# Products that nobody reads on TensorE, between the last out-projection and the first expert

### What does this kernel compute?

```python
x = x + mixer(layernorm(x), ...)          # in-projection, conv, chunked scan, gate, out-projection
h = layernorm(x)
probs = softmax(h @ gate_w.T)             # 12 experts
rw, sel = top_k(probs, 2); rw = rw / rw.sum(-1)
# per expert: the first 427 tokens of its list (position by a running count)
#   xs = h[tok]; y = silu(xs @ w1.T * (xs @ w3.T)) @ w2.T; out[tok] += y * weight
out = x + moe(h)
```

### What was edited?

TensorE gets an `idle(count)` that issues products into a bank that is free at that time, and calls of it before, between and behind the waits of the stretch. In the mixer's part one such product has 256 columns (128x256), in the experts' part 96 columns (128x96). No result of them is read.

```diff
+            def idle(count):
+                for _ in range(count):
+                    nc.tensor.matmul(IP[0][:, 0:BT], lowR[:, :], WH[:, 0, 0:BT], start=True, stop=True)
...
+            pe.wait_ge(a_piece, BLOCKS * NC)
+            idle(7)
+            pe.wait_ge(v_rs[1], (BLOCKS - 1) * CHAIN[1] + 1)
+            idle(14)
+            for q in range(Q):
+                pe.wait_ge(v_out, (BLOCKS - 1) * Q + q + 1)
+                idle(5)
+            pe.wait_ge(v_rs[2], (BLOCKS - 1) * CHAIN[2] + 1)
+            idle(12)
+            for q in range(Q):
+                pe.wait_ge(v_rs[2], BLOCKS * CHAIN[2]) if q == 0 else pe.wait_ge(a_xn2, (BLOCKS - 1) * Q + q)
+                idle(5)
             gate_turn(BLOCKS - 1)
+            idle(3)
             gates(BLOCKS - 1)
+            idle(8)
+            pe.wait_ge(v_lg, BLOCKS)
+            idle(5)
+            pe.wait_ge(a_exps, 2)
+            idle(25)
...
+            def idle(count):
+                for _ in range(count):
+                    nc.tensor.matmul(bank[7][:, 0:PART * EXPERTS], NEGR[:, :], HOT[:, 0:PART, :].rearrange("p t e -> p (t e)"), start=True, stop=True)
             pe.wait_ge(a_mat, 2)
-            pe.wait_ge(v_oh, TOPK)
+            for k in range(TOPK):
+                pe.wait_ge(v_oh, k + 1)
+                idle(2 + 5 * k)
             pe.wait_ge(v_inc, 1)
...
+            idle(35)
             for k in range(N2):
...
+                if k % PART == PART - 1 and k < N2 - 1:
+                    idle(9)
             mm.then_inc(p_slots, 1)
+            idle(6)
+            pe.wait_ge(v_ix, 1)
+            idle(50)
```

### What did one profiled run look like?

The page is one execution under the profiler, slowest core; times in us unless marked ns, Lnnn a source line. Parts: engine busy times, 40 slices in busy tenths (PEclk is TensorE's granted clock), DMA queues, the critical chain, the costliest instruction groups (busy, mean ns, idle before and its releaser), DMA issues. The chain is left out here.

```text
span 1249.8 us, 22390 instructions
## 1 busy us (share of the span) xinstructions
PE 1092.5 (87%) x7476; PEld 970.6 (78%) x7476; DVE 920.1 (74%) x2306; ACT 578.0 (46%) x1325; POOL 445.6 (36%) x322
## 2 busy tenths in 40 slices
PE   5799999999999999999999999999999673598740
PEld 5688988888888888888888888889898563475530
DVE  6786969696969696969696969687877666586530
ACT  5644545454545454545444445444444223275520
POOL 2222222222222223232314141414141513778863
PEclk9889999989999999999999999999999785598875
DMA  8100101111001000111101010102010021398975
GB/s 256 35 1 18 52 18 52 35 34 35 35 35 35 35 35 35 35 37 33 52 19 51 18 53 17 61 8 69 1 52 1 18 96 51 89 221 203 173 103 66
DMA packets 42911, 70.98 MB, mean 57 GB/s; under 512 B 7866, under 2 KB 14778, under 8 KB 42786
## 3 DMA queue, kind: packets, MB, share of 16 engines
q1 hardware_dynamic: 33490, 48.17, 11.6%
q0 software_dynamic: 9312, 21.44, 9.2%
HBM read 42.20 MB, written 28.44 MB: 57 GB/s over the span
## 5 line engine op out<-in xcount | busy, mean ns | idle before, releaser
L395 PE MATMUL bank<-uL,WH 128*128 128x256 f32 x1088 | 330.4, 304 | 11.4 <-ACT XC L723 8.9
L395 PE MATMUL bank<-uH,WL 128*128 128x256 f32 x1088 | 312.7, 287 | 0.0
L395 PE MATMUL bank<-uH,WH 128*128 128x256 f32 x1088 | 312.4, 287 | 0.0
L395 PEld LDWEIGHTS bank<-uL,WH 128*128 128x128 f32 x1088 | 212.6, 195 | 29.4 <-ACT XC L723 13.8
L395 PEld LDWEIGHTS bank<-uH,WL 128*128 128x128 f32 x1088 | 212.9, 196 | 1.1
L395 PEld LDWEIGHTS bank<-uH,WH 128*128 128x128 f32 x1088 | 212.1, 195 | 0.0
L1020 DVE SCALAR_TENSOR_TENSOR XC<-RAW,CW,XC 128x256 f32<-128x256 f32 x384 | 167.0, 502 | 0.0
L739 ACT ACTIVATE SZ<-bank 128x256 f32<-128x256 f32 x128 | 47.2, 379 | 200.4 <-PE bank L395 200.4
L715 ACT COPY RAW<-bank 128x256 f32<-128x256 f32 x144 | 54.0, 375 | 182.1 <-DVE XC L1020 93.4
L353 POOL COPY S<-SN 128x512 f32<-128x512 f32 x16 | 9.8, 611 | 313.4 <-PE bank L558 313.4
L337 POOL TENSOR_TENSOR AH<-A1H,TAB 128x1024 fp32r<-128x1024 f32 x31 | 62.0, 2001 | 157.9 <-PE bank L515 144.9
(11 more groups left out here) (227 smaller groups left out, 2372.7 us busy)
## 6 DMA issues: line engine op xcount, KB each, us to landing
U<-u SPq DMA_DIRECT2D x16, 512.0 KB, 3.7
X<-u SPq DMA_DIRECT2D x16, 512.0 KB, 3.8
out<-X SPq DMA_DIRECT2D x16, 512.0 KB, 2.8
normed<-XN SPq DMA_DIRECT2D x16, 512.0 KB, 2.8
W<-w SPq DMA_DIRECT2D x12, 256.0 KB, 3.3
W<-w SPq DMA_DIRECT2D x24, 128.0 KB, 4.5
XC<-w_in SPq DMA_DIRECT2D x2, 512.0 KB, 6.4
XD<-w_in SPq DMA_DIRECT2D x2, 512.0 KB, 8.1
```

The lines of the kernel that those rows point to most:

```text
L395: mm = nc.tensor.matmul(out, w[:, c, wcols], x[:, c, ucols], start=k == 0, stop=k == 3 * DC - 1)
```

### How fast was the old version?

| what | us |
|---|---|
| median of 3 runs (lowest to highest) | 1246.4 (1245.53 to 1248.05) |
| the profiled execution's own time / its span | 1251.94 / 1249.8 |
| busy TensorE, VectorE, ScalarE, GpSimd | 1092.5, 920.1, 578.0, 445.6 |
| mean granted TensorE clock of the span | 0.915 |

### What happened to the run time?

About level: a run takes 0.47% more time than it did.

The kernel became slower: median 1253.01 us (1249.56 to 1256.09, 20 runs) against 1245.97 us (1243.23 to 1251.21, 20 runs) before; the ratio is 1.0047 with a 95% interval of 1.0036 to 1.0059, that is 5.9 us (4.5 to 7.4). The profiled execution took 1251.09 us, its span is 1249.0 us. That span is no longer than the one shown of before, since the loop of 16 blocks, which the change leaves alone, ended 5.5 us earlier in this execution. So both traces are measured from the last real products of that loop (line 574).

A forecast was written before the change was run, and what follows sets the result against it. The prediction took TensorE's 1.2 GHz clock before expert 1 as the limit, with GpSimd setting the later end. Gains of 6.9 us, with half of expert 0's 3.1 us kept, gave 5.3 us; less 0.5 us: 1241.6 us, range 1236 to 1248 us.

The forecast's parts named there:

- the added products would hold the clock at 2.4 GHz: Between the last step and expert 0: padding keeps TensorE at 2.4 GHz where real products ran at 1.2 GHz.
- 0.5 us for the chance that they would not: Stretch before expert 0: deduction of 0.5 us in case gaps let the clock fall and padding delays real work.
- The forecast's own way to the other side: Slot batches: clock falls, nine products stretch each beyond 2.87 us, 2 to 3 us lost, 1249 us; chance of slower 0.14.
- Gate transposes and gate product: Last block of the mixer, softmax waits for them: 5.56 us halves at full clock, about 2.8 us less.
- Last slot batch: Last of eight batches, the only one in front of the indices: 1.95 us, about 1.0 us saved at full clock.
- expert 0's transposes: Start of expert 0: 4.47 us at the low clock against expert 1's 2.52 us at the high one, 1.9 us saved.
- its first layer: Expert 0's first layer: 4.21 us would be near 2.1 us but then waits for bank copies; 1.2 us counted.
- the sum for a held clock: All gains in front of expert 1, from the mixer's gate work through expert 0's first layer: 6.9 us.
- half of the 3.1 us won in expert 0: Expert 0 to the end, which hangs on GpSimd's gathers and adds: half of 3.1 us kept, total gain 5.3 us.

### Why was the prediction wrong?

The main cause: the padding that the change puts into the experts' part consists of 96-column products, and with these the clock stood at 1.2 GHz while TensorE, which works in order, did them in front of real work. Nine of them between two slot batches took 1.9 us, so that batches came every 3.63 us instead of every 2.87 us, the pace of VectorE, 4.8 us more from the first of the eight to the last. 50 of them stand ahead of expert 0, and take 10.90 us: from VectorE's copy of the indices to expert 0's transposes it took 10.92 us (1076.78 to 1087.70 us), where with the gather alone it had been 9.02 us (1079.52 to 1088.54 us), 1.9 us more. The mixer's padding, 256-column products, won 2.1 us. Together the stretch from the end of the mixer's loop to expert 0's transposes grew by 4.6 us in the trace; the timed runs grew by 5.9 us (4.5 to 7.4). Without the products between the batches the kernel took 1247.07 us, ratio 0.9986 to the kernel before, timed beside it; with padding in the mixer's part alone 1245.08 us, ratio 0.9997; with padding in the experts' part alone 1253.13 us, ratio 1.0061.

Point by point:

- That the added products would hold the clock at 2.4 GHz: this was the step that failed. The forecast took the added products as enough to hold the clock and took off only 0.5 us for the chance that they would not. In the mixer's part, with 256-column products, the clock stayed at 1.00 until 1039.5 us. In the experts' part it fell and did not return in the 56 us from 1040 to 1096 us, with TensorE busy for 55.63 us. The Trainium skill (TensorE: Matmul & The Clock Gate, What's actually happening) says that the throttled clock is the default and that activity releases it. The trace agrees for the mixer's part and disagrees for the experts' part, if activity is read as TensorE's busy time in the profile; the measurement decides.
- The forecast's own way to the other side (the clock falls, padding at an estimated 0.2 us each stretches the batches past VectorE's beat of 2.87 us, with a delayed barrier, 1249 us) was the one that happened, and its size for one product was right: 0.21 us. It was summed too low: the nine products take 1.9 us behind a batch of 1.75 us and overrun the beat by 0.76 us, over seven beats 5.3 us, of which 0.5 us was paid back since the last batch no longer waited for GpSimd. The barrier was delayed by 0.3 us: VectorE waited 0.81 us there instead of 0.54 us. The 50 products ahead of expert 0, 1.9 us, were left out of it. That sum needed only the beat and the two durations, and should have stood beside the gain with a much larger chance.
- Gate transposes and gate product, 2.8 us forecast: 2.5 us less busy time, and the first slot batch starts 2.1 us earlier. The clock of this term held, in the change too; its size was 0.7 us too high.
- Last slot batch 1.0 us, expert 0's transposes 1.9 us, its first layer 1.2 us: nothing in the change. With 384-column padding that filled the waits the clock stayed at 1.00, and the batch took 1.09 us instead of 1.95 us, the transposes 2.74 us instead of 4.47 us, the first layer 2.56 us instead of 4.21 us. Expert 1 started 6.5 us earlier; 6.9 us was the forecast. So the sum for a held clock was near, but it did not apply to this change.
- That half of the 3.1 us won in expert 0 would be kept to the end: where the 384-column padding held the clock, the trace shows hardly anything of it kept. Expert 0 itself gained 3.4 us there, and its transposes began 3.1 us earlier, but expert 6, which waited 5.93 us for its gather behind GpSimd's row of adds and gathers, started only 0.7 us earlier, and the end came 0.5 us earlier. The timed runs say 2.6 us faster (0.4 to 4.7), which is too wide to tell how much was kept.

Not settled: what in the wide products holds the clock. The runs changed their width together with their number and spacing; the tight comparison is that 20 of 384 columns in a row raised it after 5.3 us and 50 of 96 columns in 10.90 us did not. Width is not the whole of it: in the kernel with those 20, three of 384 columns between two slot batches did not raise it in 12 us with TensorE busy throughout.

### What carries over to other kernels?

Before padding an engine that works in order, price the padding at the low clock: if a beat or a wait can't hold it at that price, a clock that falls turns the padding into a delay of every beat. See in the windows that the padding really holds the clock, since a busy TensorE is no sign of it, and build it from products in which the trace has shown the clock high. And ask how far a head start travels: where the clock was held here, expert 1 was 6.5 us early and expert 6, whose gather stood behind GpSimd's own row of work, 0.7 us.

### What did the runs show of the hardware?

- TensorE was busy 55.63 us of 56 us (1040 to 1096 us in the change) and its clock stayed at 1.2 GHz all the time, most of it in 96-column products with a weight load each and in 144-column slot products. It rose at 1097.5 us, 9.8 us after the start of expert 0; in the kernel before it rose 8.1 us after that start.
- The clock mostly fell 3.8 to 4.7 us after TensorE's last steady work at 2.4 GHz, much the same whether it then waited or did nine 96-column products: 4.7 us in the kernel before (from 1023.6 us), 3.8 us with the experts' part padded alone (from 1016.5 us), 4.0 us in the change and 4.3 us without products between the batches (from the end of the mixer's padding, the nine products behind it), 4.3 us with the mixer's part padded alone (nothing behind it), 4.1 us in the gap behind 14 products of 384 columns. Once it fell sooner: 2.5 us after the last of the 20 products of 384 columns, where it had been up for only 3.4 us.
- A stretch of the kernel that no change touches ended anywhere between 1016.0 and 1023.1 us in the profiled executions. A change of 5 us could be seen in one trace only by measuring from a common product.
